# Adding a matrix and its transpose in PSUM with identity products, and the join of a fused attention and mixture-of-experts layer

## The diff under test

VectorE's pass add_a is gone. TensorE now makes A plus its transpose in each bank: first the identity as weights with a tile of A as the moving 512 columns, which opens the accumulation, then four products with a block of A as weights and the identity as the moving 128 columns, which accumulate onto it. The transposes were single instructions of TensorE's turning mode; they are ordinary float32 products now. The join adds the bank to the blended rows and waits for the blend in place of add_a.

```diff
--- before.py
+++ after.py
@@ -842,16 +842,10 @@
                     dve.wait_ge(sm("sigmoid_made"), NT * b + t + 1)
                     dve.scalar_tensor_tensor(A[:, t, :], S[:, t, :], thr[:, t:t + 1], A[:, t, :], ALU.is_ge, ALU.mult).then_inc(sm("masked"), 1)
 
-            def add_a(b):
-                for t in range(NT):
-                    dve.wait_ge(sm("blended"), NT * b + t + 1)
-                    dve.wait_ge(sm("masked"), NT * b + t + 1)
-                    dve.tensor_tensor(x1[b % 2][:, t, :], x1[b % 2][:, t, :], A[:, t, :], ALU.add).then_inc(sm("a_added"), 1)
-
             def join(b):
                 for t in range(NT):
                     dve.wait_ge(sm("a_turned"), NT * b + t + 1)
-                    dve.wait_ge(sm("a_added"), NT * b + t + 1)
+                    dve.wait_ge(sm("blended"), NT * b + t + 1)
                     dve.tensor_tensor(x1[b % 2][:, t, :], bank(t), x1[b % 2][:, t, :], ALU.add).then_inc(sm("joined"), 1)
                 for t in range(NT):
                     dve.wait_ge(sm("joined"), NT * b + t + 1)
@@ -1070,7 +1064,6 @@
                 top(0, t)
             pick_rank(0)
             mask(0)
-            add_a(0)
             join(0)
             low_gate()
             low_z(0)
@@ -1118,7 +1111,6 @@
                                 top(b + 1, t)
                             pick_rank(b + 1)
                             mask(b + 1)
-                            add_a(b + 1)
                     else:
                         if s == 1:
                             route_c()
@@ -1207,8 +1199,9 @@
             def turn_a(b):
                 pe.wait_ge(sm("masked"), NT * (b + 1))
                 for t in range(NT):
+                    pe.matmul(bank(t), ident[:], A[:, t, :], start=True, stop=False)
                     for j in range(NT):
-                        ins = pe.transpose(bank(t)[:, j * P:(j + 1) * P], A[:, j, t * P:(t + 1) * P], ident[:])
+                        ins = pe.matmul(bank(t)[:, j * P:(j + 1) * P], A[:, j, t * P:(t + 1) * P], ident[:], start=False, stop=(j == NT - 1))
                     ins.then_inc(sm("a_turned"), 1)
 
             def turn_z(b):
```

## What the kernel has to compute

```python
def xattn(h, adj_raw, Wq, Wk, gamma_raw):          # h: (4, 512, 128), adj_raw: layernorm of x, (4, 512, 512)
    ...
    sim = jnp.einsum('bhnd,bhmd->bnm', Q, K) / (jnp.sqrt(jnp.float32(d)) * H)
    threshold = jax.lax.top_k(sim, k)[0][:, :, -1:]                 # k = 153 of 512
    A_learned = jax.nn.sigmoid(sim) * (sim >= threshold)
    A_learned = (A_learned + jnp.swapaxes(A_learned, -1, -2)) * 0.5
    gamma = jax.nn.sigmoid(gamma_raw)
    return (1.0 - gamma) * adj_raw + gamma * A_learned
...
x = x + xattn(ctx_512, _layernorm(x), ...)
x = x + ffn(_layernorm(x), ...)    # 8 experts of width 352, 2 for each token, and a shared expert of width 704
```

## The kernel as it stood

| | before |
|---|---|
| time, median of 3 | 650.15 us (650.01 to 650.34) |
| profiled execution, its time and its span | 649.52 us, 647.6 us |
| mean granted TensorE clock | 0.94 of full speed |
| TensorE busy (products) | 558.4 us, 86% |
| TensorE busy (weight loads) | 308.6 us, 48% |
| VectorE busy | 341.6 us, 53% |
| ScalarE busy | 230.9 us, 36% |
| GpSimd busy | 219.1 us, 34% |

### One profiled run, no edit

How to read it: one execution, slowest core, us unless ns; L and a number is a source line. 1 busy time by engine, 2 the same in 40 slices (tenths; PEclk the granted TensorE clock), 3 DMA queues, 4 the chain that set the end, 5 groups by cost and what they waited for, 6 DMA issues and landing times.

```text
span 647.6 us, 9629 instructions
## 1 busy us (share of the span) xinstructions
PE 558.4 (86%) x2796; PEld 308.6 (48%) x2797; DVE 341.6 (53%) x813; ACT 230.9 (36%) x433; POOL 219.1 (34%) x335
## 2 busy tenths in 40 slices
PE   6158996799997799939799899999999999999990
PEld 4037542244443344424354465565665665665650
DVE  2796895576886788766997323223223223223220
ACT  2781457864623364154533112122122122122110
POOL 3442413105040224003513234344344344344332
PEclk9569998799999799969979999999999999999995
DMA  7990203023001300050131625435435435434333
GB/s 263 371 384 3 81 1 134 2 93 119 1 1 65 131 0 2 0 208 12 52 128 32 212 58 81 82 65 81 81 65 81 81 65 81 81 66 80 65 37 45
DMA packets 32171, 56.46 MB, mean 87 GB/s; under 512 B 3336, under 2 KB 13832, under 8 KB 32144
## 3 DMA queue, kind: packets, MB, share of 16 engines
q0 software_dynamic: 8736, 20.45, 18.4%
q1 hardware_dynamic: 21824, 34.89, 15.4%
q10 hardware_dynamic: 1584, 0.79, 0.5%
HBM read 37.24 MB, written 18.87 MB: 87 GB/s over the span
## 4 chain that ended last, share of the span: by engine, by line
PE 59%; DVE 19%; ACT 7%; DMA 6%; issue 4%; POOL 2%; SPq 1%; POOLq 0%; ACTq 0%; DVEq 0%
PE ps L1365 21%; PE ps L1382 14%; PE ps L1270 9%; PE ps L1255 5%; DVE junk L760 3%; PE ps L1282 3%; DMA out<-room,ridx 2%; PE ps L1260 2%; PE ps L1374 2%; DVE w_sb L898 2%; DMA w_sb<-in_L_ffn_sw 2%; DVE st L858 1%; PE ps L1277 1%; ACT w_sb L604 1%; DVE arena L918 1%
## 5 line engine op out<-in xcount | busy, mean ns | idle before, releaser
L1365 PE MATMUL ps<-w_sb,room 128*128 x936 | 146.1, 312 | 2.7 <-DVE room L1054 2.7
L1365 PEld LDWEIGHTS ps<-w_sb,room 128*128 128x128 f16 x936 | 91.1, 98 | 68.9 <-issue 24.6
L1382 PE MATMUL ps<-arena,room 128*128 (+1 forms) x234 | 106.8, 593 | 0.0
L513 POOL DMA_INDIRECT out<-room,ridx x39 | 62.5, 1602 | 117.0 <-issue 97.4
L1270 PE MATMUL ps<-sw_sb,arena 128*128 128x512 f32 x192 | 93.2, 626 | 5.7 <-DVE arena L918 5.7
L680 ACT ACTIVATE room<-ps,scl 128x352 f32<-128x352 f32 x39 | 21.6, 554 | 212.7 <-PE ps L1365 212.7
L1149 DVE SCALAR_TENSOR_TENSOR room<-ps,scl,room 128x352 f32<-128x352 f32 x39 | 22.8, 584 | 132.5 <-ACT room L680 132.5
L1255 PE MATMUL ps<-arena 128*128 128x512 f16 x352 | 82.8, 389 | 2.5 <-DVE arena L918 2.5
L1158 DVE TENSOR_SCALAR room<-ps,room 128x512 f32<-128x512 f32 x39 | 29.3, 751 | 67.0 <-PE ps L1382 42.1
L1270 PEld LDWEIGHTS ps<-sw_sb,arena 128*128 128x128 f32 x192 | 34.7, 195 | 54.9 <-issue 47.8
L500 POOL DMA_INDIRECT room<-z_rows,gidx x39 | 40.9, 1048 | 55.3 <-PE ps L1282 52.7
(11 more groups left out here) (198 smaller groups left out, 717.0 us busy)
## 6 DMA issues: line engine op xcount, KB each, us to landing
w_sb<-in_L_ffn_w SPq DMA_DIRECT2D x16, 704.0 KB, 7.3
arena<-in_x SPq DMA_DIRECT2D x4, 1024.0 KB, 8.2
z_rows<-room SPq DMA_DIRECT2D x4, 1024.0 KB, 4.3
out<-arena SPq DMA_DIRECT2D x4, 1024.0 KB, 4.6
arena<-in_L_ffn_w SPq DMA_DIRECT2D x8, 512.0 KB, 4.9
w_sb<-in_L_ffn_sw SPq DMA_DIRECT2D x2, 1280.0 KB, 8.1
arena<-in_L_ffn_w SPq DMA_DIRECT2D x8, 192.0 KB, 5.7
sw_sb<-in_L_ffn_sw SPq DMA_DIRECT2D x1, 1280.0 KB, 13.0
```

The source lines that it names most:

```text
L513: gp.indirect_dma_start(out=out[:], out_offset=bass.IndirectOffsetOnAxis(ap=ridx[par][:], axis=0), in_=ysb[par], in_offset=None, compute_o ...
L1365: ins = pe.matmul(bank(EH + 2 * par + a)[:, 0:FI], zgT[par][:, hz, k, :], w13_v[:, bass.ds(e + E * a, 1), k, hw, :].rearrange("p a i -> p ...
L1382: ins = pe.matmul(bank(EY + par), hgT[par][0:m, c, :], w2_v[0:m, bass.ds(e, 1), c, :].rearrange("p a n -> p (a n)"), start=(c == 0), stop= ...
```

## On the chip

Slower: a run takes 3.3% more time than it did.

| | before | after |
|---|---|---|
| time, median | 650.08 us (4 runs, 649.28 to 650.34) | 672.08 us (4 runs, 668.27 to 673.74) |
| ratio, 95% interval | | 1.0332 (1.0284 to 1.0381) |
| profiled execution, its time and its span | 649.52 us, 647.6 us | 673.29 us, 671.4 us |
| TensorE busy (products) | 558.4 us | 583.0 us |
| VectorE busy | 341.6 us | 332.6 us |

The change made the kernel 3.3% slower, some 22 us. VectorE works 9 us less, TensorE 24.6 us more.

A forecast was written before the change was run, and what follows sets the result against it. The prediction took the join to become bound by TensorE, 5.1 us later in each of three batches and 3.8 us in the first. These sum to 19.1 us, all passed on: 669 us, range 664 to 677 us.

The forecast's parts named there:

- the path through the join: Chain of waits in all four batches: VectorE's join needs TensorE's turned tile; statistics, normed rows, weight splitting and next gate follow.
- The removed additions: VectorE's four additions, 2.49 us in the third batch: removal shortens nothing there; only in the first batch do they end last.
- The identity product: TensorE ahead of the join: two float32 passes 0.43 us apart at 512 columns, 0.86 us a tile.
- The block products: TensorE's four blocks per tile: two passes each at 0.12 us, 0.97 us, taking a tile from 0.44 to 1.83 us.
- the delay of a batch: End of the join in the third batch: 201.8 instead of 196.7 us, 5.1 us later; same taken for second and fourth.
- The fear that the weight loads would cost their recorded 0.19 us each: Block products on TensorE: if their loads don't hide, a tile takes 2.4 us and the whole 678 us.
- The first batch: End of the join in the first batch: 61.0 against 57.2 us, 3.8 us later.
- The sum: Delays of the four batches' joins: 3 x 5.1 + 3.8 = 19.1 us, all passed on, giving 669 us.
- strongest way to a faster kernel: One-pass block products, identity product overlapping the shared expert's drain, four additions (4 x 2.5 us) saved: 640 us; faster, chance 0.02.

## Afterwards

### Why the time rose, and where the prediction held and missed

**The cause.** The change made the kernel slower, 672.08 us instead of 650.08. TensorE now needs 1.75 us of float32 passes for each tile of 128 rows instead of 0.44 us, in the one place where VectorE, and the whole chain behind it, waits for that tile. Turning took one pass of 0.11 us for a block. In its place come eight block passes of 0.11 us and an identity product of two passes over 512 columns, 0.86 us. From the first turning instruction to the end of the join it took 7.9 us instead of 3.1 in the second to fourth batch, and instead of 4.4 in the first. What follows (statistics, scale, normed rows, turning z, splitting weights, the next gate) gave nothing back: the four stretches from turning A to turning z grew by 3.85, 4.77, 4.77 and 4.78 us, 18.2 us together, and the stretches between them did not get shorter in sum.

**A second path of nearly the same length.** VectorE's wait isn't all of it. Behind turning A, TensorE has 8.5 us of the shared expert to do before it may turn z. In the third batch turning A took it 7.00 us (205.16 to 212.16) instead of 1.75 (193.56 to 195.31), 5.25 us more. Before, it had 1.02 us of idle time ahead of turning z, and after, 0.54 us; that gives the 4.77 us. So even a join that cost VectorE no time at all would have left z at least 5.25 - 1.02 = 4.2 us later in such a batch, by TensorE's own order. This is worked out from the traces; no run tested it. The forecast named only the path through the join, which is the longer one, by 0.54 us.

**The removed additions repay nothing.** The prediction said that the four passes of VectorE (2.5 us a batch) end while TensorE is still busy with the shared expert, except in the first batch. With them taken out alone (the sum then lacks A), the kernel took 649.95 against 650.59 us, no difference that can be measured; the stretch got 1.3 us shorter in the first batch and stayed at 11.3 us in the others. With four such passes put back into the changed kernel it took 670.94 us, no more than the 672.08 without them (1.0319 and 1.0332 times the kernel before, each beside its own runs of it). This step was right. Saved work on an engine that already waits became idle time: in the third batch VectorE stood idle for 3.07 us ahead of the join where it had been 0.67 (4.38 us with the whole change).

**The identity product.** Its price, 0.86 us a tile, was read from the spacing of the shared expert's passes and held. Added alone to the kernel before, it made a tile 1.30 us and the kernel 661.99 us, 11.4 us more. It didn't hide: the kernel issues it only when all four tiles of A are masked, and the blocks that the join waits for stand behind it in TensorE's order.

**The block products.** That a plain float32 block product is two passes where turning is one was right: 128 are recorded for 64 blocks. With only this exchanged the kernel took 654.77 us, 4.2 us more. The pass was mis-sized a little: 0.12 us against 0.11 measured. The 0.12 was 1.94 us of the chain of waits, divided by 16 products of 78 columns; from the start of the first to the start of the next instruction these took 337.10 - 335.26 = 1.84 us, 0.115 each. (The recorded 1.91 us of 16 turning passes gives 0.12 too by division, and not the 0.11 that the forecast wrote; from start to start it is 0.11.) The step that missed is this term of the sum, 0.97 us for a tile against 0.89, which made the delay of a batch 5.1 us in the forecast and 4.77 measured. The fear that the weight loads would cost their recorded 0.19 us each did not come true: 32 passes with 32 loads took 3.6 us.

**The parts don't add up to the whole.** The identity product alone lengthened the stretches by 10.9 us and the plain blocks alone by 4.5 us, 15.4 together, while the whole change cost 18.2. Before, VectorE needed 0.62 us a tile and TensorE 0.44, so VectorE set the pace of the join; the first 0.18 us a tile that TensorE gets slower are nearly free, some 0.5 us a batch. In the first batch the additions, which ended after TensorE's first tile was turned, covered 1.3 us more. Each part alone enjoys that allowance, and both together enjoy it only once.

**The first batch.** The forecast was 3.8 us; 3.5 us come from the join (7.89 us after the first turning instruction instead of 4.43). Another 0.4 us were not foreseen: TensorE was still at its warming products (74 of them, the last weight load until 69.73 us; they do no work of the layer and only fill its waits) when the normed rows were ready at 69.4 us, and turned z at 69.85. Before, it had stood idle for 0.42 us and began 0.05 us after the last normed row. The two misses cancelled, so that the first batch came out at 3.85 us by luck.

**The sum, and what stays open.** Forecast were 19.1 us on the path and 669 us. The trace has 18.2 us, and the times 22.0 us, and 20.4 us in the other comparison (with VectorE's passes put back). The range of 664 to 677 us held the time. The forecast of 669 us was 3 us low although its path was 0.9 us too long, so its closeness is not the sum's alone. In the profiled pair 5.6 us lie where nothing was changed. Of these, 2.0 us came before the first changed instruction: the first batch of x landed at 19.64 instead of 17.68 us. In the four experiments it landed at 17.73, 19.16, 19.65 and 19.66 us, the last with turning merely replaced by plain products, so this is not of the change. Another 2.6 us came with a load of x that VectorE awaited for 6.06 instead of 4.74 us, in a stretch whose granted clock was 0.97 instead of 1.00. The four experiments show 4.78 to 4.86 us and a clock of 1.00 there, among them the one with TensorE's instructions as after the change; only the changed kernel itself has no second trace. The parts outside the four stretches took 602.6 us in the profiled run before, 604.2 to 606.1 us in the experiments and 608.2 us after: the profiled pair are the two ends of this scatter. Whether 2 to 4 us of the median are more than this scatter was not settled: the ratio's lower bound of 1.0284 is 18.5 us.

**The other side.** The forecast's strongest way to a faster kernel, 640 us, needed block products of one pass and additions of VectorE on the path in every batch. The plain blocks took two passes each, and the additions were on the path in one batch of four.

### What to carry to other kernels

Before moving work from one engine to another, look at which of the two the join between them waits for: here VectorE already waited for TensorE, so what left VectorE bought next to nothing and what came to TensorE was paid nearly in full, four times. Look also at how much idle time the engine that takes the work has on its own path: here it was 1.0 us for 5.2 us of new work. Price a float32 product by its recorded passes and by the time from start to start, not by the instruction in the source or the recorded length of a group, which holds the tail of its last one: turning a 128x128 block costs one pass, the same block as an accumulating product two, and an identity product of 512 columns as much as eight turned blocks. Where both engines pace a pipeline of tiles, the slower one sets it, so the cost of a part must be taken against the pace of the other engine, and two parts together can cost more than the sum of each alone.

### What the runs showed of the hardware

A float32 product of 512 columns costs 0.86 us in two recorded passes, at a granted clock of 1.00. The 16-bit products of the shared expert have the same 512 columns; after the change, 16 of them take 241.81 - 238.36 = 3.45 us, 0.216 us each, also at 1.00:

```profile
238.36 3.61 PE L1248 MATMUL ps<-arena 128*128 128x512 f16 x16
241.81 1.89 PE L1253 MATMUL ps<-arena 128*128 128x512 f16 x8
```

The ratio is 4. The Trainium skill (FP8 and Floating Point Precision, section TensorE Precision Notes) says that true float32 takes four passes through the array; by that rule, the trace agrees: each of the two recorded passes costs two 16-bit ones.

Turning a float32 block costs 0.11 us, the plain product of the same block 0.22 us, with the same operands, a factor of 2 (16 passes in 195.31 - 193.56 = 1.75 us against 32 in 200.19 - 196.62 = 3.57), each pass with its own weight load. The Trainium skill (TensorE: Matmul & The Clock Gate, section Terms) calls the transposing mode four times faster for float32. The trace differs: the factor measured here is 2, and for blocks that each need a weight load the measurement decides. No run shows what the mode would give without the loads.

Weight loads of 128x128 float32 blocks are recorded with 0.19 us each, yet 31 of them stand in 3.54 us beside their products, so the recorded length is not what a load adds. Whether they cost nothing is not shown. In the kernel before, 32 float32 passes with weights of the same size and only 78 columns take 346.22 - 342.58 = 3.64 us, 0.114 each, as long as the passes of 128 columns:

```profile
342.58 3.80 PE L1277 MATMUL ps<-room 128*128 128x78 f32 x32
346.22 5.55 PE L1270 MATMUL ps<-sw_sb,arena 128*128 128x512 f32 x12
```

So at 78 columns it is not the number of columns that sets the 0.11 us. The weight load, which comes once with each pass, may set it there; no run here separates the two.
